# Low parts of q and k for token parts 1 to 3 computed on Pool from SBUF copies, with new instruction orders

**Trace summary.** One profiled execution on the slowest core, in us unless ns is written; L12 is line 12 of the kernel. 1 busy time (PEld: TensorE's weight loads), 2 busy tenths in 40 slices (PEclk: granted clock), 3 DMA queues, 4 the chain that ended last, 5 costly groups with the idle time before them and its releaser, 6 DMA issues.

```text
span 107.7 us, 2198 instructions; the slowest of 8 cores (106.1 to 107.7 us)
## 1 busy us (share of the span) xinstructions
PE 97.6 (91%) x592; PEld 56.8 (53%) x592; DVE 80.9 (75%) x336; ACT 75.0 (70%) x181; POOL 56.6 (53%) x127
## 2 busy tenths in 40 slices
PE   4958989999989999998999999999999999999830
PEld 1316768867643653762454544545555346687610
DVE  0458299799999999999999999897976102447571
ACT  3961326212493985989679979999999999769900
POOL 7956928939170741638138030920574548238880
PEclk9996799999999999999999999999999999999999
DMA  2977064452001704720000000001002000000142
GB/s 52 304 173 241 10 238 128 148 168 64 0 0 46 228 6 163 218 97 0 6 0 0 0 6 6 3 0 55 0 0 63 7 0 0 0 0 0 55 146 97
DMA packets 7403, 7.34 MB, mean 68 GB/s; under 512 B 736, under 2 KB 7136, under 8 KB 7392
## 3 DMA queue, kind: packets, MB, share of 16 engines
q1 hardware_dynamic: 7104, 6.95, 21.1%
q10 hardware_dynamic: 288, 0.26, 0.8%
HBM read 2.10 MB, written 1.05 MB: 29 GB/s over the span
## 4 chain that ended last, share of the span: by engine, by line
PE 54%; DVE 15%; POOL 13%; issue 11%; ACT 4%; POOLq 1%; DVEq 0%
PE ps_bank L577 16%; DVE masked_scores L823 10%; PE ps_bank L561 9%; PE ps_bank L543 7%; POOL ln_rstd L950 6%; PE ps_bank L517 5%; PE ps_bank L604 5%; PE ps_bank L586 3%; PE ps_bank L496 3%; DVE m_raw L823 2%; POOL ln_veps L976 2%; PE ps_bank L594 2%; PE ps_bank L622 2%; PE ps_bank L552 1%; ACT xT L669 1%
## 5 line engine op out<-in xcount | busy, mean ns | idle before, releaser
L823 DVE CUSTOM_DVE_ANT_0 masked_scores<-ps_bank,causal 128x128 bf16<-128x128 f32 (+3 forms) x128 | 54.1, 484 | 2.2 <-PE ps_bank L543 1.8
L705 ACT ACTIVATE PT<-ps_bank 128x512 f32<-128x512 f32 x80 | 42.7, 618 | 4.4 <-PE ps_bank L561 4.0
L1002 POOL TENSOR_SCALAR_AFFINE_SELECT PT<-PT 128x512 f32<-128x512 f32 x32 | 19.5, 635 | 24.4 <-ACT PT L705 24.3
L543 PE MATMUL ps_bank<-KS,QS 64*128 64x128 f32 (+3 forms) x128 | 24.8, 355 | 0.0
L561 PE MATMUL ps_bank<-QS,KS 64*128 64x512 f32 x80 | 22.4, 434 | 0.3 <-ACT oT_raw L711 0.3
L577 PE MATMUL ps_bank<-PT,V 128*32 128x512 f32 x160 | 20.5, 602 | 0.0
L543 PEld LDWEIGHTS ps_bank<-KS,QS 64*128 64x128 f32 x128 | 14.2, 185 | 8.1 <-DVE m_raw L823 2.9
L561 PEld LDWEIGHTS ps_bank<-QS,KS 64*128 64x128 f32 x80 | 11.2, 184 | 8.8 <-DVE m_raw L823 3.1
L950 POOL TENSOR_TENSOR ln_rstd<-ln_veps,powexp 128x1 f32<-128x1 f32 (+1 forms) x21 | 12.1, 577 | 1.8 <-POOL ln_veps L956 0.2
L823 DVE DVE_READ_ACCUMULATOR2_ANT m_raw<- 128x1 f32 x128 | 10.3, 81 | 0.0
L517 PE MATMUL ps_bank<-xT,wqkv_sb 128*128 128x256 f32 x32 | 9.5, 449 | 0.9 <-ACT xT L669 0.8
(11 more groups left out here) (76 smaller groups left out, 122.8 us busy)
## 6 DMA issues: line engine op xcount, KB each, us to landing
QS<-q_split SPq DMA_DIRECT2D x12, 256.0 KB, 2.9
block_out<-xhat SPq DMA_DIRECT2D x8, 128.0 KB, 1.8
x_sb<-x SPq DMA_DIRECT2D x7, 128.0 KB, 4.6
KS<-k_split SPq DMA_DIRECT2D x12, 64.0 KB, 2.2
wout_sb<-wout SPq DMA_DIRECT2D x1, 512.0 KB, 5.7
wqkv_sb<-wqkv SPq DMA_DIRECT2D x1, 256.0 KB, 3.7
x_sb<-x ACTq DMA_DIRECT2D x1, 128.0 KB, 2.9
wqkv_sb<-wqkv ACTq DMA_DIRECT2D x1, 128.0 KB, 4.0
```

The lines of the kernel that those rows point to most:

```text
L543: last = nc.tensor.matmul(bank("max", n)[:, w * i:w * (i + 1)], QS[row:row + TILE, b, s, P * qt:P * (qt + 1)], KS[row:row + TILE, b, s % T ...
L705: nc.scalar.activation(PT[:, s % RING, :], bank("s", s)[:], ACT.Exp).then_inc(exp_done, 1)
L823: nc.vector.tensor_tensor_reduce(out=masked_scores[:, done % 3, 0:w], in0=bank("max", n)[:, w * i:w * (i + 1)], in1=causal[:, S - w:S], sc ...
L1002: nc.gpsimd.affine_select(out=v, in_=v, compare_op=ALU.is_ge, fill=0.0, base=0, pattern=[[0, HG], [1, P]], channel_multiplier=-1).then_inc ...
```

**Old kernel.**

| What | Value |
|---|---|
| Time, median of 3 runs | 110.11 us (109.46 to 120.77) |
| Time of the profiled execution | 109.41 us |
| Span of its slowest core (all cores 106.1 to 107.7 us) | 107.7 us |
| PE busy | 97.6 us (91%) |
| DVE busy | 80.9 us (75%) |
| ACT busy | 75.0 us (70%) |
| POOL busy | 56.6 us (53%) |
| Chain that ended last | PE 54%, DVE 15%, POOL 13%, issue 11%, ACT 4% |
| Granted TensorE clock, mean of the slowest core | 0.984 |

**Computes.**

```python
# x: (16, 512, 256)
q = LN(x) @ Wq.T ; k = LN(x) @ Wk.T ; v = LN(x) @ Wv.T     # 16 / 4 / 4 heads of 16
scores = einsum('bhqd,bhkd->bhqk', q, k) * 16 ** -0.5 + causal
out = (softmax(scores) @ v) @ Wo.T
x = x + LN(out)
y = LN(x)
x = x + LN(y @ weight.T + y.reshape(..., 4, 64).sum(-2) @ disha)
```

**Change tried.** For parts 1 to 3, Pool subtracts the high part from a copy in SBUF. For k the copy is kvT, which ACT already makes for v; for q ACT makes a new one, q_whole. Part 0 stays on DVE. A PSUM bank of a q or k projection is free once ACT's two copies are made. The place tables of all engines and the banks are new. Cut to its core:

```diff
 PE_AT = {
-    "project_kv": dict(enumerate([-999, -996, -996, 100], 0)),
-    "project_q": dict(enumerate([-1000, -997, -995, -991], 0)),
-    "turn_v": dict(enumerate([-998, -994, -993, 300], 0)),
-    "turn_o": dict(enumerate([500, 1500, 2800, 4601, 6701, 7901, 7902, 7903], 0)),
-    "turn_o_normed": dict(enumerate([700, 1701, 3100, 6101, 6702, 7902, 7903, 7904], 0)),
-    "out_project": dict(enumerate([900, 1800, 3400, 6700, 7900, 7903, 7904, 7904], 0)),
-    "ffn": dict(enumerate([1700, 2800, 7900, 7904, 7905, 7906, 7907, 7907], 0)),
+    "project_kv": dict(enumerate([-999, -998, -996, 100], 0)),
+    "project_q": dict(enumerate([-1000, -998, -995, -992], 0)),
+    "turn_v": dict(enumerate([-998, -996, 301, 601], 0)),
+    "turn_o": dict(enumerate([600, 1300, 2700, 4900, 7900, 7901, 7903, 7904], 0)),
+    "turn_o_normed": dict(enumerate([800, 1601, 3001, 5300, 7902, 7902, 7904, 7905], 0)),
+    "out_project": dict(enumerate([1000, 1800, 3300, 6700, 7903, 7904, 7905, 7905], 0)),
+    "ffn": dict(enumerate([1600, 3000, 7901, 7905, 7906, 7907, 7908, 7908], 0)),
...
 ACT_AT = {
+    "keep_q": dict(enumerate([-998, -993, 300], 1)),
...
 DVE_AT = {
-    "low_k": dict(enumerate([-994, -991, 400, 2701], 0)),
-    "low_q": dict(enumerate([-995, -992, 1200, 2700], 0)),
+    "low_k": dict(enumerate([-996], 0)),
+    "low_q": dict(enumerate([-997], 0)),
...
 POOL_AT = {
+    "low_k": dict(enumerate([-997, 0, 300], 1)),
+    "low_q": dict(enumerate([-997, 301, 701], 1)),
...
+        q_whole = sb("q_whole", [P, SLOTS, 2 * PW])
...
+                elif before == "project_kv" and i in POOL_AT["low_k"]:
+                    pe.wait_ge(k_high_ready, i + 1)
+                    pe.wait_ge(vT_ready, i + 1)
...
+                elif before == "project_q" and i in POOL_AT["low_q"]:
+                    pe.wait_ge(q_high_ready, i + 1)
+                    pe.wait_ge(q_kept, i - min(POOL_AT["low_q"]) + 1)
...
+            def keep_q(j):
+
+                n = j - min(POOL_AT["low_q"])
+                act.wait_ge(q_in_psum, j + 1)
+                if n >= SLOTS:
+                    act.wait_ge(q_low_pooled, n - SLOTS + 1)
+                nc.scalar.mul(q_whole[:, j % SLOTS, :], bank("project_q", j)[:], SCALE).then_inc(q_kept, 1)
...
+            def low_k(j):
+                pool.wait_ge(k_high_ready, j + 1)
+                pool.wait_ge(vT_ready, j + 1)
+                nc.gpsimd.tensor_tensor(k_split[:, j % SLOTS, LOW, :], kvT[0:KVD, j % SLOTS, :],
+                                        k_split[:, j % SLOTS, HIGH, :].bitcast(F32), ALU.subtract).then_inc(k_low_pooled, 1)
+
+            def low_q(j):
+                pool.wait_ge(q_high_ready, j + 1)
+                pool.wait_ge(q_kept, j - min(POOL_AT["low_q"]) + 1)
+                nc.gpsimd.tensor_tensor(q_split[:, j % SLOTS, LOW].rearrange("p i t -> p (i t)"), q_whole[:, j % SLOTS, :],
+                                        q_split[:, j % SLOTS, HIGH].rearrange("p i t -> p (i t)").bitcast(F32),
+                                        ALU.subtract).then_inc(q_low_pooled, 1)
```

More of the change, by code:

```diff
@@ L18 @@
 PE_AT = {
-    "max_tile": dict(enumerate([-995, -995, -995, -995, -995, -994, -993, -991, -991, -991, -991, 0, 100, 200, 200, 200, 200,
[5 rows of a table removed]
[L25 to L28, removed]
-    "project_kv": dict(enumerate([-999, -996, -996, 100], 0)),
@@ L30 @@
-    "project_q": dict(enumerate([-1000, -997, -995, -991], 0)),
-    "turn_v": dict(enumerate([-998, -994, -993, 300], 0)),
-    "wf_means": dict(enumerate([-996], 0)),
-    "turn_o": dict(enumerate([500, 1500, 2800, 4601, 6701, 7901, 7902, 7903], 0)),
-    "turn_o_normed": dict(enumerate([700, 1701, 3100, 6101, 6702, 7902, 7903, 7904], 0)),
-    "out_project": dict(enumerate([900, 1800, 3400, 6700, 7900, 7903, 7904, 7904], 0)),
-    "turn_x2": dict(enumerate([1500, 2200, 4600, 7902, 7902, 7905, 7906, 7907], 0)),
@@ L37 @@
-    "ffn": dict(enumerate([1700, 2800, 7900, 7904, 7905, 7906, 7907, 7907], 0)),
+    "max_tile": dict(enumerate([-995, -995, -995, -995, -993, -993, -993, -993, -993, -992, -991, 0, 0, 101, 200, 200, 300,
[5 rows of a table added]
+    "turn_m": dict(enumerate([-993, 300, 1001, 2101, 3500, 4901, 6201, 6701], 0)),
+    "pv": dict(enumerate([302, 1100, 1100, 2100, 2300, 2300, 3500, 3800, 4200, 4500, 5301, 5700, 6200, 6700, 7300, 7300,
+        7900, 7900, 7903, 7903], 0)),
+    "transpose_x": dict(enumerate([-1000, -998, -997, -994], 0)),
@@ new lines @@
+    "project_kv": dict(enumerate([-999, -998, -996, 100], 0)),
+    "project_q": dict(enumerate([-1000, -998, -995, -992], 0)),
+    "turn_v": dict(enumerate([-998, -996, 301, 601], 0)),
+    "wf_means": dict(enumerate([-997], 0)),
+    "turn_o": dict(enumerate([600, 1300, 2700, 4900, 7900, 7901, 7903, 7904], 0)),
+    "turn_o_normed": dict(enumerate([800, 1601, 3001, 5300, 7902, 7902, 7904, 7905], 0)),
+    "out_project": dict(enumerate([1000, 1800, 3300, 6700, 7903, 7904, 7905, 7905], 0)),
+    "turn_x2": dict(enumerate([1100, 2700, 4901, 7900, 7905, 7906, 7907, 7908], 0)),
@@ L38 @@
+    "ffn": dict(enumerate([1600, 3000, 7901, 7905, 7906, 7907, 7908, 7908], 0)),
 }
 ACT_AT = {
[L40 to L52, removed]
+    "copy_mT": dict(enumerate([-993, 300, 1000, 2100, 3301, 4800, 6200, 6701], 0)),
@@ new lines @@
+    "copy_xT": dict(enumerate([-1000, -998, -997, -994], 0)),
+    "high_k": dict(enumerate([-999, -996, -994, 301], 0)),
+    "high_q": dict(enumerate([-1000, -995, -994, 0], 0)),
+    "keep_v": dict(enumerate([-999, -997, -996, 100], 0)),
+    "keep_q": dict(enumerate([-998, -993, 300], 1)),
+    "take_v": dict(enumerate([-998, -995, 301, 800], 0)),
+    "copy_o": dict(enumerate([301, 1100, 2301, 4500, 6700, 7500, 7901, 7902], 0)),
+    "copy_oT": dict(enumerate([800, 1601, 3001, 5100, 7901, 7902, 7904], 0)),
@@ L53 @@
+    "ln2_squares": dict(enumerate([1000, 1801, 3300, 6701, 7903, 7904, 7904], 0)),
+    "ln3_squares": dict(enumerate([1101, 2300, 7400, 7902, 7904, 7905, 7908, 7908], 0)),
+    "copy_x2T": dict(enumerate([1100, 2600, 4800, 7700, 7904, 7906, 7907], 0)),
+    "ln4_squares": dict(enumerate([1600, 3000, 7900, 7905, 7906, 7907, 7908], 0)),
+    "scale_f": dict(enumerate([1800, 3200], 0)),
 }
 DVE_AT = {
-    "ln1_stats": dict(enumerate([-1000, -999, -998, -997, -995], 0)),
-    "ln1_var": dict(enumerate([-1000, -999, -998, -996, -993], 0)),
@@ L57 @@
-    "ln1_apply": dict(enumerate([-999, -999, -997], 0)),
-    "low_k": dict(enumerate([-994, -991, 400, 2701], 0)),
-    "low_q": dict(enumerate([-995, -992, 1200, 2700], 0)),
[L60 to L70, removed]
+    "ln1_stats": dict(enumerate([-1000, -1000, -999, -998, -996], 0)),
+    "ln1_var": dict(enumerate([-1000, -1000, -999, -997, -995], 0)),
+    "ln1_apply": dict(enumerate([-1000, -1000, -998], 0)),
+    "low_k": dict(enumerate([-996], 0)),
+    "low_q": dict(enumerate([-997], 0)),
@@ new lines @@
+    "sum_wf": dict(enumerate([-996], 0)),
+    "wo_rows": dict(enumerate([-994], 0)),
+    "wf_rows": dict(enumerate([-995], 0)),
+    "wf_columns": dict(enumerate([-994], 0)),
+    "norm_o": dict(enumerate([2300, 3700, 5200, 7700, 8701, 8701, 8701, 8701], 0)),
+    "copy_oT": dict(enumerate([8701], 7)),
+    "ln2_var": dict(enumerate([8702], 7)),
+    "ln2_apply": dict(enumerate([3200, 4600, 6400, 8700, 8701, 8701, 8702, 8702], 0)),
+    "copy_x2T": dict(enumerate([8703], 7)),
+    "ln4_var": dict(enumerate([8704], 7)),
@@ L71 @@
+    "finish_last": dict(enumerate([8702, 8702, 8703, 8703, 8704, 8704], 2)),
 }
 POOL_AT = {
[L73 to L79, removed]
@@ L80 @@
-    "ln4_rstd": dict(enumerate([1100, 1500, 3100, 3102, 3102, 3102, 3103, 3103], 0)),
-    "finish_out": dict(enumerate([1102, 2300], 0)),
+    "ln1_rstd": dict(enumerate([-1000, -1000, -999, -999, -998], 0)),
+    "ln1_apply": dict(enumerate([-999, -997], 3)),
+    "low_k": dict(enumerate([-997, 0, 300], 1)),
+    "low_q": dict(enumerate([-997, 301, 701], 1)),
+    "ones_k": dict(enumerate([-995], 1)),
+    "zero_q": dict(enumerate([-1000, -998, -996, 300], 0)),
+    "split_max": dict(enumerate([-997, 0, 700, 1100, 1501, 1800, 2100, 2200], 0)),
@@ L82 @@
+    "ln2_rstd": dict(enumerate([700, 1100, 1501, 2300, 3101, 3101, 3102, 3104], 0)),
+    "slack4": dict(enumerate([800, 1400, 3100, 3101, 3103, 3103, 3105, 3105], 0)),
+    "ln4_rstd": dict(enumerate([1000, 1400, 3102, 3104, 3104, 3104, 3105, 3105], 0)),
+    "finish_out": dict(enumerate([1500, 1700], 0)),
 }
 SP_AT = {
-    "stack_high_k": dict(enumerate([1, 2, 5, 8], 0)),
-    "stack_low_k": dict(enumerate([1, 3, 4, 8], 0)),
+    "stack_high_k": dict(enumerate([1, 3, 4, 6], 0)),
+    "stack_low_k": dict(enumerate([2, 3, 5, 6], 0)),
@@ L86 @@
     "stack_high_q": dict(enumerate([0, 2, 5, 7], 0)),
-    "stack_low_q": dict(enumerate([0, 1, 6, 8], 0)),
-    "stack_m": dict(enumerate([3, 3, 5, 8, 8, 8, 9, 9], 0)),
-    "store_out": dict(enumerate([8, 8, 9, 9, 9, 9, 9, 9], 0)),
+    "stack_low_q": dict(enumerate([1, 3, 6, 7], 0)),
```

(29 more changed lines are left out.)

**Forecast.** The prediction took DVE to set the pace up to about 60 us and PE after it. 110.1 us less 1.1 for DVE's relief plus 0.3 for the tail gave 109.3, rounded to 109.2 us, range 107.3 to 111.0.

**Outcome.** New time over old: 0.989, so faster.

The kernel after took 109.38 us (median of 14 runs, 107.54 to 110.96), the kernel before 110.10 us (median of 14 runs). The medians differ by 0.7 us. The ratio after to before is 0.989, with a 95% interval of 0.9845 to 0.9935, about 1.1% or 1.2 us faster; it counts the fast executions alone, 6 of the 14 of the kernel after.

What follows compares the result with a forecast made beforehand.

Steps and rivals of the forecast that it cites:

- most likely no change beyond 2%: Whole kernel: chance 0.77 of ending within 2%, 0.15 of faster by over 2%, 0.08 of slower by over 2%.
- main term: DVE, six subtractions taken off: 3.3 us less work, about 2.2 us on the path, 1.1 us gained.
- DVE is full and sets the pace, so taking work from it brings time.: DVE, full from about 20 us, was said to set the pace up to about 60 us, and PE after it.
- DVE loses 3.3 us, 2.2 us of it on the path, and PE lets through about half, 1.1 us.: DVE: three q subtractions of 0.686 us and three k of 0.409 leave; 1.1 us of gain reaches the end.
- Pool's longer subtractions fit, ACT's copies stand where it is not full, and neither costs anything.: Pool gains 6.5 us and ACT 1.8 us of work, said to fit in stretches where neither is full.
- The way in which the forecast had the time end slower: Pool's subtractions ahead of masks and maxima splits, and the tail's PE work, cost about 1 us more each: 111.3 us.
- The tail loses 0.3 us, as unit 4's two turns move behind the last score tile.: In the tail, unit 4's two turns move behind the last score tile, counted as 0.3 us against the gain.

**Why the prediction was right in its number and wrong in a step.**

**The time.** Forecast were 109.2 us, 107.3 to 111.0, and most likely no change beyond 2%. Measured were 109.38 us against 110.10 before, and a ratio of 0.989. That the number came out so well is in part luck, as its main term stood for something that by itself brings nothing.

**"DVE is full and sets the pace, so taking work from it brings time."** This step failed. With the six subtractions left out altogether and the orders kept the kernel took 110.02 us, ratio 1.0008. As the traces read, DVE was full because the old order of PE's instructions gave it about as many score tiles as it could reduce beside its subtractions. Around the first output projection PE's stream stood where it had stood, to 0.03 us, and DVE waited 0.9 us for its next tile; its last maxima came no sooner. That adding the same work once more cost 1.8% did not show the opposite: PE's fixed order holds DVE back when it has less to do, and DVE holds PE back when it has more.

**The main cause of the measured gain** is the pair of changes, and neither half. The low parts left DVE, and the new orders let that count. Measured in all four corners, as ratios of time: old orders with the work on DVE 1, old orders with it on Pool 1.0124, new orders with it on DVE 1.0269 (1.0168 with the first pair placed better), new orders with it on Pool 0.989. New orders with the work nowhere came to 0.9794 (0.9666 to 0.9921), old orders with it nowhere to 1.0008. On cores whose clock did not fall, taking the work off DVE to Pool is worth 2.4 us in the new orders (from 107.7 to 105.3 us) and costs 1.3 us in the old ones (from 106.2 to 107.5 us). The traces show how: PE's new order issues score tiles sooner, for instance three tiles of 512 keys ahead of the first output projection instead of one, so that DVE fills the freed time with maxima.

**"DVE loses 3.3 us, 2.2 us of it on the path, and PE lets through about half, 1.1 us."** DVE's busy time fell by 2.65 us on core 5 (80.88 to 78.23), less than the sum of the durations, which overlap a little. The size was right in the whole change: the last turned maxima came 2.4 us sooner, and the output projection at which the chain that ended last leaves PE 1.10 us sooner. But the term stood for DVE's relief alone, whose size in the old orders is 0, and the prediction put nothing down for the new orders. What was not let through is also seen: PE does twelve matmuls more between its last score tiles and that projection, and needs 1.23 us more there.

**"Pool's longer subtractions fit, ACT's copies stand where it is not full, and neither costs anything."** In the new orders this is off by about 0.5 us: with both left out the cores whose clock did not fall span 104.8 us, with them 105.3. In the old orders, with the move alone, they cost 1.3 us there. The way in which the forecast had the time end slower, 1 us for Pool's subtractions ahead of masks and splits, was near in size and not in kind: the subtraction between two masks was done 0.3 us before the second could start. What came late was ACT's exponential, by 0.82 us, of which 0.48 are ACT's new copy of q ahead of it and 0.34 were there before, behind a DMA queue that had waited for Pool's low part. Pool's durations, taken as at most 1.45 and 0.73 us, were 1.276 and 0.724 us.

**"The tail loses 0.3 us, as unit 4's two turns move behind the last score tile."** They did move, six matmuls that take about 0.7 us of PE's time by the chain's rows (0.44 for four, 0.22 for two), and they are part of the 1.23 us above. What they alone cost at the end no run shows. From the projection at which the chain leaves PE to the last instruction nothing was lost: both kernels need 10.60 us on core 6. Forecast were 1.1 less 0.3, 0.8 us in all, and the cores whose clock did not fall gained 0.9.

**What stays open.** The new orders went in together. The traces show PE's tile order at work, but no run changed it alone, so what the banks and the orders of ACT, Pool, DVE and the DMA queue add is not separated.

**What to carry to other kernels.**

An engine shown as full for 40 us is not yet the bottleneck: in a hand-ordered kernel the order of the engine that feeds it may have been fitted to its load. Leave the work out altogether before moving it; if the time stays, look at which instruction of the feeding engine stands ahead of the next tile, and change that order together with the move. Judge a new order only with the load that it was made for, as it can be worse than the old one without it. And look at what stands behind the moved work and its copies, in the engines and in the DMA queue: there the old orders lost 1.3 us.

**What the runs showed of the hardware.**

Leaving the last microseconds of a span aside, the granted clock of a core fell in one of two places, at 8 to 16 us or at 24 to 36 us, and the cores in which it fell ended 0.5 to 3.7 us behind undisturbed ones of the same execution. In that of the kernel after, core 4 spans 108.8 us at a clock of 0.962 and core 5 105.1 us at 0.989. Stretches of core 4:

```profile
6.00:8.00 2.00, 0.55 (x3) 0.35 (x4) 0.97 (x3) 0.89 (x1) 1.75 (x5) 1.00 1.05 311
8.00:10.00 2.00, 1.23 (x4) 0.90 (x4) 1.44 (x7) 0.59 (x1) 1.70 (x4) 0.59 0.88 260
10.00:12.00 2.00, 2.00 (x6) 1.59 (x5) 0.80 (x4) 0.00 (x0) 1.31 (x4) 0.50 0.08 29
```

Core 4 had PE busy for 0.55 of 2 us at 6 to 8 us, and then its clock fell, to 0.50 at 10 to 12 us, which is 1.2 GHz; it ended 3.7 us behind core 5, which had PE busy for 1.54 us there and no fall. Low activity there does not always bring a fall: in the new orders with the low parts left out, core 5 had 0.59 us at 6 to 8 us and kept its clock. The kernel's time is that of its slowest core, so a gain of 1 us on every core can be hidden by one such fall. The second place shows on no core in the profiles before and after. It showed at 30 to 36 us on three cores with the subtractions moved alone in the old orders, and at 24 to 30 us on one core when they ran twice and on four cores when DVE did them in the new orders (on three with the first pair later). Of these four core 7 had it behind a stretch in which PE was busy for 1.45 of 2 us; core 0 of the same execution had 1.39 there and kept its clock, so what decides it is not shown. In that execution the core with no fall spans 107.6 us, those with one fall 109.0 to 109.4, and the two with both 110.3 and 110.5.

PE's busy time did not show the gain: 79.5 us at 20 to 108 us on core 5 before, 79.3 us after. The Trainium skill, "Perfetto Trace Analysis", section "Identifying the Most-Contended Engine", says that matmul occupancy is no good measure of how close PE is to its limit, because pipelined matmuls look smaller in a trace. This case's traces are in line with it, as PE shows 19.41 and 19.67 of 20 us at 40 to 60 us in two kernels that move at different speeds.
